# Decay loads of a gated delta rule: eight rows of sixteen partitions or sixteen of eight, and their place in SyncE's queue

### What does this kernel compute?

```python
H, DK, DV, GG = (16, 128, 128, 16)
NG = DK // GG                                   # 8 decay groups of a head
q = _l2norm(_short_conv(hidden @ Wq, conv_q).reshape(B, T, H, DK)) * SCALE
k = _l2norm(_short_conv(hidden @ Wk, conv_k).reshape(B, T, H, DK))
v = _short_conv(hidden @ Wv, conv_v).reshape(B, T, H, DV)
g_eff = -jnp.exp(A_log)[:, None] * jax.nn.softplus((hidden @ Wf1 @ Wf2).reshape(B, T, H, NG) + dt_bias)
g_eff = jnp.repeat(g_eff, GG, axis=-1)          # 16 channels of a head share one decay
beta = jax.nn.sigmoid(hidden @ Wb)

def step(S, inp):
    qt, kt, vt, gt, bt = inp
    S = S * jnp.exp(gt)[..., None]
    err = jnp.einsum('bhk,bhkv->bhv', kt, S)
    S = S + kt[..., None] * (bt[..., None] * (vt - err))[:, :, None, :]
    return (S, jnp.einsum('bhk,bhkv->bhv', qt, S))
```

### What was edited?

In the host's layout, the key and query channels of a head are reordered in the projection weights and in the convolution taps: channel 16 g + r (decay group g, r from 0 to 15) goes from partition 16 g + r to partition 8 r + g. The source of each decay load follows: its outermost dimension is now 16 copies of the 8 rows, where it was 8 rows of 16 copies. Values, gates and what the sums over channels give stay the same.

In SyncE's queue, levels 0 to 4 now come first, then the next group's value, key and query weights, levels 5 and 6, the output weights, arrays 7 and 8, and last the next group's gate weights. Before, the order was: 0, 1, value, key and query weights, output weights, 2, gate weights, 3 to 8.

```diff
-                        src = decay_dram[k][head * NG:(head + 1) * NG, :].unsqueeze(1).broadcast_to([NG, P // NG, T])
+                        src = decay_dram[k][head * NG:(head + 1) * NG, :].unsqueeze(0).broadcast_to([P // NG, NG, T])
                         sp.dma_start(dec[:, k % 2, b * T:(b + 1) * T], src).then_inc(dec_loaded[k % 2], 16)
 
-                load_decay(0)
-                load_decay(1)
+                for k in range(SMALL):
+                    load_decay(k)
                 sp.wait_ge(*PU.full(("proj", grp, PRE - 1)))
                 if more:
                     gw.load_vkq(sp, grp + 1)
+                for k in range(SMALL, LEVELS):
+                    load_decay(k)
                 if grp:
                     sp.wait_ge(*PU.full(("out", grp - 1, TPB - 1)))
                 sp.dma_start(wo[:, :, :], w["L0_attn_Wo"][group_columns(grp), :].rearrange("(b p) n -> p b n", p=P)
                              ).then_inc(wo_loaded, 16)
-                load_decay(2)
+                for k in range(LEVELS, NL):
+                    load_decay(k)
                 if more:
                     sp.wait_ge(gate_added, TPB * (grp + 1))
                     gw.load_gate(sp, grp + 1)
-                for k in range(3, NL):
-                    load_decay(k)
...
-    conv = [x["L0_attn_conv_" + m].reshape(H, P, TAPS).transpose(1, 0, 2) for m in "vkq"]
+    for m in "kq":
+        by_decay = x["L0_attn_W" + m].reshape(D, H, NG, P // NG).transpose(0, 1, 3, 2)
+        out["L0_attn_W" + m] = by_decay.reshape(D, H * P)
+    conv = [x["L0_attn_conv_v"].reshape(H, P, TAPS).transpose(1, 0, 2)]
+    for m in "kq":
+        by_decay = x["L0_attn_conv_" + m].reshape(H, NG, P // NG, TAPS).transpose(0, 2, 1, 3)
+        conv.append(by_decay.reshape(H, P, TAPS).transpose(1, 0, 2))
```

More of the change, by code:

```diff
@@ L2647, in layouts @@
     out = {k: x[k] for k in (
-        "L0_attn_Wq", "L0_attn_Wk", "L0_attn_Wv", "L0_attn_Wf1", "L0_attn_Wf2", "L0_attn_Wb", "L0_attn_A_log",
+        "L0_attn_Wv", "L0_attn_Wf1", "L0_attn_Wf2", "L0_attn_Wb", "L0_attn_A_log",
         "L0_attn_dt_bias", "L0_attn_Wg", "L0_attn_bg", "L0_attn_norm_w", "L0_attn_Wo", "L0_ffn_router_w",
```

### What does the profiler show before the change?

The page is one execution under the profiler, slowest core; times in us unless marked ns, Lnnn a source line. Parts: engine busy times, 40 slices in busy tenths (PEclk is TensorE's granted clock), DMA queues, the critical chain, the costliest instruction groups (busy, mean ns, idle before and its releaser), DMA issues. The chain is left out here.

```text
span 1173.7 us, 25488 instructions; the slowest of 8 cores (1159.0 to 1173.7 us)
## 1 busy us (share of the span) xinstructions
PE 928.8 (79%) x10554; PEld 642.3 (55%) x10554; DVE 570.0 (49%) x1263; ACT 458.7 (39%) x1219; POOL 359.2 (31%) x311
## 2 busy tenths in 40 slices
PE   5663578943889637799468789995799899997998
PEld 3232457633576425576357655563456566666665
DVE  5843474734638534566551322235786433334433
ACT  2530384512565322755245331101787243333111
POOL 0554750647703655317852200006440000000000
PEclk8776798975889967999686989998899899999999
DMA  4273302243101443021330031312370004000331
GB/s 113 81 172 114 120 23 73 54 136 104 62 27 49 108 136 110 3 73 52 115 108 2 1 109 54 99 52 70 107 254 3 1 1 150 1 1 1 115 104 58
DMA packets 56066, 88.39 MB, mean 75 GB/s; under 512 B 6320, under 2 KB 25104, under 8 KB 55952
## 3 DMA queue, kind: packets, MB, share of 16 engines
q1 hardware_dynamic: 55680, 86.50, 23.6%
q10 hardware_dynamic: 272, 0.26, 0.1%
HBM read 82.56 MB, written 4.19 MB: 74 GB/s over the span
## 5 line engine op out<-in xcount | busy, mean ns | idle before, releaser
L651 POOL TENSOR_TENSOR KQ<-KT,dec 128x512 f32<-128x512 f32 x128 | 181.5, 1451 | 87.2 <-DMA dec<-decay 87.2
L917 PE MATMUL bankQ<-KQ 128*32 128x32 f32 (+2 forms) x2944 | 79.9, 237 | 123.7 <-POOL KQ L651 106.9
L917 PEld LDWEIGHTS bankQ<-KQ 128*32 128x32 f32 (+1 forms) x2944 | 68.0, 145 | 150.3 <-POOL KQ L651 108.7
L917 PE MATMUL bankP<-XT,W 128*128 128x512 f32 x192 | 100.8, 640 | 27.3 <-DVE VT L1279 18.8
L1349 DVE TENSOR_TENSOR KQ<-QT,dec 128x1024 f32<-128x1024 f32 x28 | 42.6, 1520 | 84.8 <-DMA dec<-decay 84.1
L1760 PE MATMUL e_bank_d<-e_dn,e_hT 128*128 128x256 f32 (+1 forms) x288 | 78.7, 405 | 0.0
L798 ACT ACTIVATE Qd<-Rc 32x256 f32<-32x256 f32 x160 | 66.0, 412 | 19.0 <-DVE Rc L1422 17.5
L692 POOL TENSOR_TENSOR yrs<-yms,mhalf 128x4 f32<-128x4 f32 x16 | 16.2, 1011 | 187.0 <-DVE yms L1300 187.0
L1811 DVE TENSOR_TENSOR e_hT<-e_sg,e_bank_u 128x512 f32<-128x512 f32 (+2 forms) x54 | 27.1, 507 | 84.4 <-PE e_bank_u L1746 69.4
L917 PEld LDWEIGHTS bankP<-XT,W 128*128 128x128 f32 x192 | 33.6, 199 | 62.2 <-DVE VT L1279 23.2
L1799 ACT ACTIVATE e_sg<-e_bank_g 128x512 f32<-128x512 f32 (+1 forms) x36 | 17.7, 491 | 127.3 <-PE e_bank_g L1746 127.2
(11 more groups left out here) (314 smaller groups left out, 2115.9 us busy)
## 6 DMA issues: line engine op xcount, KB each, us to landing
dec<-decay SPq DMA_DIRECT2D x144, 256.0 KB
e_gu<-in_L_ffn_gate_up SPq DMA_DIRECT2D x18, 368.0 KB, 3.1
e_gu<-in_L_ffn_gate_up SPq DMA_DIRECT2D x9, 512.0 KB, 3.6
e_dn<-in_L_ffn_down SPq DMA_DIRECT2D x36, 128.0 KB, 3.6
l_W<-in_L_ffn_kv_wT SPq DMA_DIRECT2D x8, 512.0 KB, 8.9
decay<-KQ SPq DMA_DIRECT2D x9, 256.0 KB, 2.0
W<-in_L_attn_Wv SPq DMA_DIRECT2D x4, 512.0 KB, 5.9
W<-in_L_attn_Wk SPq DMA_DIRECT2D x4, 512.0 KB, 8.2
```

The costliest lines, as they stand in the source:

```text
L651: last = nc.gpsimd.tensor_tensor(out[:, v], a[:, v], b[:, v], ALU.mult)
L917: return nc.tensor.matmul(out, lhsT, rhs, start=first, stop=last)
```

### How fast was the old version?

| | |
|---|---|
| median of 3 runs (lowest to highest) | 1180.8 us (1166.76 to 1288.72) |
| profiled execution, its own time; span of its slowest core | 1175.54 us; 1173.7 us |
| spans of the 8 cores | 1159.0 to 1173.7 us |
| busy: PE, DVE, ACT, POOL | 928.8, 570.0, 458.7, 359.2 us |
| decay loads | 144 of 256.0 KB, issued from 56.1 to 601.6 us |
| 80 to 110 us: PE busy, granted clock, DMA share, rate | 12.39 us, 0.66, 0.45, 140 GB/s |
| 230 to 260 us, the same | 18.55 us, 0.83, 0.45, 127 GB/s |
| 260 to 300 us, the same | 15.97 us, 0.55, 0.34, 114 GB/s |
| 300 to 350 us, the same | 42.72 us, 0.88, 0.08, 30 GB/s |
| second group, SyncE issues | output weights 235.00, level 2 from 235.47, gate weights 249.45, bias 249.86, level 3 from 250.42 us |
| second group, PE waits for POOL's scaled keys, 230 to 310 us | 28.8 us |

### What did the forecast say?

The prediction took the chain of decay load, GpSimd key scaling and TensorE pairs to bound the kernel while pairs form. Its terms, 34 + 16 + 5 = 55 us from 1175 to 1180, gave about 1122 us, range 1102 to 1145 us.

### What happened to the run time?

Faster: a run takes 4.6% less time than it did.

| | before | after |
|---|---|---|
| undisturbed executions of the first comparison | 1166.76 to 1180.8 us | 1115.3, 1125.74, 1113.54 us |
| ratio after to before, 95% interval | | 0.9539 [0.9406, 0.9673] |
| timed once more on one chip: median; ratio | 1172.14 us | 1113.68 us; 0.9493 [0.9465, 0.9522] |
| profiled execution: its own time; span of its slowest core | 1175.54; 1173.7 us | 1115.3; 1113.5 us |
| granted clock, mean of each core | 0.869 to 0.885 | 0.895 to 0.916 |

In two other executions of the kernel after, one die ran at a granted clock of 0.77 to 0.79 and they took 1219.6 and 1221.8 us; the ratios leave such executions out on both sides.

The account below looks back on a forecast made before the run.

Parts of the forecast that it names:

- the pairs' chain: While a head group's pairs form: decay load, GpSimd key scaling, TensorE pairs bound the kernel; TensorE idled 106.9 us for GpSimd.
- The term for the gate weights: First three groups: with level 3 no longer behind the gate weights, each matches the last group; 3 x 11.4 = 34 us.
- The term for level 2 and the wider loads: All four groups: earlier level 2 issue and sixteen outermost rows remove the wait for level 2; some 16 us.
- The term for the opening load: First group: its opening load no longer shares the engines with the next weights; about 5 us.
- The remark that the clock may rise: Whole kernel: time a little below the forecast if the clock rises with less idling; no size given.
- GpSimd's own scaling leaves about 35 us: Key norms to end of level 5: GpSimd's scaling remains, about 35 us, so faster loads bring no more.
- The strongest way to the other side: Late value, key and query weights hold three groups' eliminations, sixteen-row loads no faster; all but 10 us lost: about 1168 us.

### Why was the prediction right?

The forecast was a gain of 55 us, to 1122 us; measured were 1113.5 to 1125.7 us in the first comparison and 1113.68 us (ratio 0.9493) in the second. The mechanism was right, and so were the two large terms. One small term was wrong, and a part of the gain was not in the sum. Below, "stretch" is GpSimd's time from the start of the key norms to the end of level 5 in one head group, the median of the eight cores.

**Main cause.** SyncE's queue is served in order. Before, the load of decay level 3 stood behind the next group's gate weights, and these wait until the present group's gates are added. In the second group the queue issued nothing from 237.99 to 249.45 us, though the buffer for level 3 was free. Then level 3 followed 0.75 MB of gate weights, and GpSimd, done with level 2, idled until it had landed: 11 to 13 us in each of the first three groups, and TensorE with it. With the gate weights alone moved to the end of the queue the kernel took 0.9677 [0.9650, 0.9704] of the time before: 38 us of the roughly 59 us. With the whole new queue order and the old layout the gain was 47 to 49 us (0.9598 and 0.9584), and the channel layout adds 10 us more.

**That the pairs' chain (load, scaling, pairs) bounds this part** was right. On the profiled slowest cores TensorE's wait for scaled keys fell by 53.7 us and the span by 60.2 us, while GpSimd's scaling took 180.2 us instead of 181.5 us.

**The term for the gate weights, 34 us, read from the last group, which has none,** was right in kind and slightly low: with them alone moved the four stretches fell by 37.5 us (199.3 to 161.8 us). Comparing the same stretch in a repetition that lacks the suspected wait gave the price before any run.

**The term for level 2 and the wider loads, 16 us over four groups,** was about right, at 14 us: between the kernel with only the gate weights moved and the kernel after, the four stretches fell from 161.8 to 147.9 us. The waits for level 2 went entirely on the profiled cores (they were 5.45, 2.74, 5.32 and 4.88 us), but small waits came elsewhere: 4.03 us before level 3 in the first group, 2.00 us before level 5 in the second.

**The term for the opening load, 5 us,** was wrong. The key norms of the first group began at 70.2 us before and 69.5 us after, and at 70.3 us in a second profiled execution of the kernel after: under 1 us. The scaling of level 0 did start 1.4 us sooner (64.2 and 62.8 us). The slowest cores of the two profiles alone would say 7.1 us (74.85 and 67.75 us), but they are the latest of the eight cores before and the earliest of the eight after.

**The remark that the clock may rise, without a price,** pointed at the part that the sum lacked. Behind the last of the four stretches, where both kernels compute the same, 10.8 us went: TensorE was busy 514.1 us instead of 524.1 us there, at a granted clock of 0.95 instead of 0.925. That this comes from less idling, as the prediction had it, is not shown. With the new layout and the old queue order the four stretches were only 4.4 us shorter, yet the clock behind them was 0.95 too, and 13.6 us went there. So the closeness of the total is in part luck: the opening load brought almost nothing, and a gain that the sum did not hold came in.

**That GpSimd's own scaling leaves about 35 us, so that faster loads bring no more,** held in groups two to four: the stretch is 36.0, 35.6 and 34.9 us. In the first group it is 41.4 us.

**The strongest way to the other side, weights that land late and hold the eliminations,** did not happen: in the trace of the kernel after, TensorE waited for no weights that the change moved. Its only waits for query weights, 3.5 us with those of its weight loads, lie ahead of 56 us, in the first group's own projections. Nor were the sixteen-row loads without effect.

**Had the prediction put the gain on the wider loads, it would have failed.** With the new layout and the old order the kernel took 0.9861 [0.9831, 0.9890]. In the first group GpSimd's wait for level 3 grew from 12.62 to 18.61 us: the earlier levels were done 10.2 us sooner, but level 3, still behind the gate weights, was ready only 4.2 us sooner.

**Left open:** what raises the granted clock behind the changed part, and with it most of the 16 us of the layout alone; and why 16-row loads behind the gate weights moved only 110 GB/s for 6 us with the engines 0.88 busy.

### What carries over to other kernels?

When an engine waits for a DMA, look first at when that DMA was issued, when its buffer was free, and what stood ahead of it in its queue; the wait alone does not tell a slow load from a late one. Here a load behind a wait that it does not need cost more than a slow load: 38 us by moving two issues, 10 us by the layout. Put the loads that the critical chain eats first, and prefetches with late conditions last. Give a broadcast load an outermost size of 16, even if that takes a channel reorder on the host, but do not count on the gain while other loads go ahead of it. And compare two kernels over all cores: the slowest core of one profile against that of another made 7 us out of less than 1.

### What did the runs show of the hardware?

- A load with 8 outermost rows used half of the core's DMA engines even with several such loads in flight: DMA shares of 0.50 and 0.51 at 152 and 189 GB/s in the kernel before. In the kernel after, with the new layout, cutting each load in two with 8 outermost rows each brought it back to 0.53, at 143 GB/s, also while the queue issued nothing.
- Twice the engines did not give twice the rate. Decay loads of 16 rows, flowing alone, kept all engines busy (share 1.04) at 275 GB/s, so each engine moved less than before. The Trainium skill, "DMA: Bandwidth & Descriptors", section "Specifications", puts a core's share of HBM at about 358 GB/s; no run here sustained that, and what held the rate lower, with eight cores loading at once, is not shown.
- A faster load can lengthen the named wait: 12.62 to 18.61 us for level 3 in the first group, with the total still shorter.
- The same work can take a different time behind a change: 584.2 us before and 573.4 us after, at granted clocks of 0.925 and 0.95.
